# Second attention with scores and maxima in six shared groups, its scatters and gathers moved between masks, and one add moved from GpSimd to VectorE

## The chip, the cores and the metric

One core of a Trainium2 chip runs the whole program, and there is one launch. The time is the device time of an execution in microseconds. The engines are TensorE (PE in the rows), VectorE (DVE), ScalarE (ACT) and GpSimd (POOL), each with a queue that it works through in order; SyncE (SP) issues plain DMAs. Indirect gathers and scatters are issued by GpSimd.

## The reference, cut to what matters

x has 32 batches of 256 rows of 128. Two layers follow each other, each with an attention and a mixture of experts, each behind a layer norm that is scaled and shifted per batch, and each result is gated per batch and added to x. The second attention, which the change is about:

```python
h = _layernorm(x, axis=-1) * (1 + ca) + sa
q, k, v = split(h @ w_attn)                       # 16 heads of 8
att = einsum('bhqd,bhkd->bhqk', q, k) / sqrt(8)
att = where(causal, att, -inf)
y = einsum('bhqk,bhkd->bhqd', softmax(att), v)
x = x + ga * (y @ w_proj)
h = _layernorm(x, axis=-1) * (1 + cb) + sb        # then the router: top 2 of 8 experts
```

## The kernel before, in words

The work runs in four stages: first attention, first experts, second attention, second experts, and a last pass that adds the experts' result to x and stores it. x stays in SBUF (the tensor `X`). The attention stages are unrolled over steps by `steps` (L287). Step b calls pieces of work for several batches: `stage(n, work)` (L291) does `work` for batch b + n if there is such a batch. Each engine has its own `step` function, a list written out by hand, and this list is the order of its queue. Semaphores (`q[...]`, waits with `wait_ge`) tie the queues together. In the second attention (`l == 1`) a batch goes through these pieces:

- GpSimd gathers the two expert rows of every token from the first experts' result (`gather_y`, L546: four indirect DMAs), ScalarE multiplies them by the gates (`gate_y`, L694: four instructions), GpSimd adds the two, multiplies by the batch's vector and adds to x (`combine_y`, L556: three instructions). SyncE loads the vector `modG` (`front_loads`, L356) and, for the end of the attention, `modB` (`back_loads`, L365).
- VectorE takes mean and variance of the rows of two batches at once, one at the front of the attention and one at its back, and finds the inverse roots by three rounds of Newton's method (`step_roots`, L1303; `rsqrt`, L1278): a chain of small instructions, each waiting for the one before. `front_norm` and `back_norm` (L1332, L1336) apply them.
- TensorE transposes the normed rows (`transposed_h`), ScalarE scales them (`copy_h`), TensorE multiplies by the qkv weights, ScalarE copies q, k (`copy_slots`, L666: slots of 16 numbers per head, of which one holds the negative row maximum) and v.
- TensorE transposes q (`transposed_q`, L929; copied by `copy_qa`, L682) and k (`transposed_k`, L936; copied by VectorE's `copy_k`, L1368).
- *Maxima*: TensorE multiplies q by k into PSUM banks 2 and 3, in six groups of 16 or 32 small products plus two that add the causal mask. VectorE takes the row maxima of each group with one reduction (`maxima`, L1376) into the q slots. Then q is transposed again, with the maxima in its slots (`transposed_qm`, L986), and copied (`copy_qm`, L688); `clear_maxima` zeroes the slots.
- *Scores*: TensorE multiplies k by q into banks 0 and 1, six groups (two halves of the heads, three kinds each), ScalarE takes the exponential of each (`exponential`, L709), GpSimd masks its diagonal part (`mask`, L521), TensorE multiplies with v (`values`, L993).
- The output is copied, transposed, divided by the sums (`copy_o`, `transposed_o`, `back_values`), transposed and projected, gated by `back_residual` (L1404, VectorE) and added to x by `residual` (L530, GpSimd). Then come `back_norm`, `back` (L536, GpSimd, scale and shift), `transposed_h2` and `router_logits`, and for each second batch the ranking on VectorE (`compare`, `count`, `choose`, `pick`, `place_rows`) with `prefix` on TensorE. `scatter_h` (L568) sends the rows to their experts' regions with four indirect DMAs per batch.

`four_groups(b, c, m)` (L941) puts score group c of batch b and maxima group m of batch b + 1 into one run of products; the two use different rows of the array. There is one pair of banks for each, so a score group waits for the exponential of the one before, and a maxima group for the reduction of the one before (L948, L955). Step b calls it seven times: (0, None), (1, 0), (2, 1), (3, 2), (4, 3), (5, 4), (None, 5). `QTx` holds the transposed q for the maxima in one buffer, `KTf` the transposed k in two.

## Time and profile before

| | us |
|---|---|
| median of three runs | 2173.38 (2168.98 to 2173.74) |
| the profiled execution | 2178.59 |
| its span | 2176.5 |
| mean granted clock of TensorE in it | 0.916 of full |
| busy: TensorE, VectorE, GpSimd, ScalarE | 1702.1, 1278.3, 1088.1, 1056.3 |
| second attention, first gather to last prefix | about 921 to 1734 |

The profile is of one execution. Times in its timeline start at the beginning of the span. Busy time of an engine leaves out register, semaphore and DMA-issuing instructions. "Idle before" in a row is the time that the engine did nothing ahead of the instruction, with what ended it behind the arrow.

### The profile page before, as it was taken

The numbers are of one execution on the slowest core, as the hardware profiler recorded it, in microseconds if no ns is written. First come the engines' busy times: TensorE is split into PE (matmuls) and PEld (weight loads), VectorE is DVE, ScalarE is ACT, GpSimd is POOL, SyncE is SP. The second block draws the span as 40 slices with busy tenths as digits, with TensorE's granted clock in tenths as the row PEclk, the third lists the DMA queues.
The fourth block names the chain that finished last, engine by engine and source line by source line (L and its number), as shares of the span: only waits on it lengthen the run. The fifth ranks groups of instructions, "written<-read, shape, count | busy, mean of one in ns | idle before, by whom it ended". The sixth has DMA issues, their size and how long they took to land. (4 is left out here: it accounts for less than half of the span.)

```text
span 2176.5 us, 47757 instructions
## 1 busy us (share of the span) xinstructions
PE 1702.1 (78%) x16481; PEld 1220.0 (56%) x16481; DVE 1278.3 (59%) x3638; ACT 1056.3 (49%) x1771; POOL 1088.1 (50%) x1392
## 2 busy tenths in 40 slices
PE   5888888872678999748888888888888549999990
PEld 2444444441368888625555555555555338888880
DVE  6888888877911221135677777777776513333337
ACT  3999999991712222114444444444443113333336
POOL 2555555551054444234657777777765523344430
PEclk7999999995589999959999999999999569999995
DMA  1011110101056666510001111111110166666657
GB/s 51 21 36 36 36 34 29 36 26 31 0 163 183 187 185 181 134 29 15 23 26 36 35 36 36 38 37 34 38 30 26 39 165 199 198 199 197 203 177 232
DMA packets 135125, 185.88 MB, mean 85 GB/s; under 512 B 17899, under 2 KB 108015, under 8 KB 134944
## 3 DMA queue, kind: packets, MB, share of 16 engines
q1 hardware_dynamic: 116576, 148.32, 22.1%
q0 software_dynamic: 17280, 34.64, 6.7%
q8 instruction: 110, 1.80, 0.4%
q10 hardware_dynamic: 1088, 0.53, 0.2%
q14 instruction: 71, 0.58, 0.1%
HBM read 146.49 MB, written 37.85 MB: 85 GB/s over the span
## 5 line engine op out<-in xcount | busy, mean ns | idle before, releaser
L527 POOL TENSOR_SCALAR_AFFINE_SELECT probs_all<-probs_all 128x512 f32<-128x512 f32 (+1 forms) x384 | 316.7, 832 | 378.2 <-ACT probs_all L715 220.6
L1179 PE MATMUL ps<-xT,probs_all 128*128 128x256 f32 x1136 | 283.9, 393 | 40.5 <-DMA probs_all<-exp 27.1
L718 ACT ACTIVATE probs_all<-ps 128x1024 f32<-128x1024 f32 x192 | 196.5, 1023 | 225.7 <-PE ps L962 123.4
L643 POOL DMA_INDIRECT y_dram<-yo,ids x142 | 139.4, 982 | 228.9 <-issue 196.9
L1179 PEld LDWEIGHTS ps<-xT,probs_all 128*128 128x128 f32 x1136 | 207.6, 193 | 82.2 <-issue 33.5
L1653 DVE COPY xT<-ps 128x256 f32<-128x256 f32 x142 | 60.3, 424 | 316.2 <-PE ps L1167 316.2
L1203 PE MATMUL ps<-probs_all,tanh 128*128 128x128 f32 x1704 | 213.5, 275 | 1.8 <-DVE yo L1674 1.2
L1203 PEld LDWEIGHTS ps<-probs_all,tanh 128*128 128x128 f32 x1704 | 207.0, 192 | 6.0 <-issue 1.5
L1382 DVE TENSOR_REDUCE QKx<-ps 128x4 f32<-128x1024 f32 x128 | 156.8, 1225 | 79.0 <-PE ps L982 77.9
L715 ACT ACTIVATE probs_all<-tanh 128x1024 f32<-128x1024 f32 x192 | 199.1, 1077 | 0.0
L962 PE MATMUL ps<-QT,KT_all 32*128 32x256 f32 x1024 | 152.3, 413 | 59.2 <-ACT probs_all L718 31.6
L706 ACT ACTIVATE tanh<-ps 128x1024 f32<-128x1024 f32 x192 | 188.5, 1055 | 6.6 <-PE ps L913 6.6
L816 ACT ACTIVATE tanh<-ps 128x1024 f32<-128x1024 f32 x71 | 72.7, 1023 | 243.5 <-PE ps L1203 225.4
L623 POOL DMA_INDIRECT xg<-h_dram,idx x142 | 136.0, 958 | 79.6 <-POOL idx L619 55.0
L1006 PE MATMUL ps<-probs_all,Vx 128*32 128x256 f32 x2048 | 159.1, 395 | 4.8 <-POOL probs_all L527 3.0
L973 PE MATMUL ps<-KT_all,QTa 32*128 32x256 f32 x1024 | 151.1, 414 | 10.9 <-DVE QKx L1382 5.8
L552 POOL DMA_INDIRECT yin<-y_dram,slots x128 | 123.7, 967 | 66.3 <-issue 34.4
L824 ACT ACTIVATE tanh<-ps,probs_all 128x256 f32<-128x256 f32 x142 | 59.5, 470 | 184.5 <-PE ps L1179 184.5
L962 PEld LDWEIGHTS ps<-QT,KT_all 32*128 32x128 f32 x1024 | 99.0, 192 | 88.5 <-ACT probs_all L718 47.5
L1386 DVE TENSOR_REDUCE QKx<-ps 128x8 f32<-128x1024 f32 x64 | 78.4, 1226 | 109.0 <-PE ps L982 109.0
L1189 PE MATMUL ps<-oT,probs_all 128*128 128x256 f32 x568 | 134.4, 379 | 0.1
L1189 PEld LDWEIGHTS ps<-oT,probs_all 128*128 128x128 f32 x568 | 102.5, 190 | 11.3 <-issue 0.3
(278 smaller groups left out, 3543.1 us busy)
## 6 DMA issues: line engine op xcount, KB each, us to landing
probs_all<-exp SPq DMA_DIRECT2D x71, 707.0 KB, 4.3
probs_all<-exp SPq DMA_DIRECT2D x71, 512.0 KB, 4.2
modB<-mod_dram SPq DMA_DIRECT2D x64, 192.0 KB, 3.2
xg<-x_dram SPq DMA_DIRECT2D x71, 130.0 KB, 3.6
y_dram<-yo SPq DMA_DIRECT2D x71, 128.0 KB
probs_all<-y_dram SPq DMA_DIRECT2D x32, 256.0 KB, 4.0
X<-x SPq DMA_DIRECT2D x32, 128.0 KB, 3.0
h_dram<-hB SPq DMA_DIRECT2D x32, 128.0 KB, 3.2
```

The lines of the kernel that those rows point to most:

```text
L527: nc.gpsimd.affine_select(out=v, in_=v, compare_op=ALU.is_ge, fill=0.0, base=0, pattern=[[0, v.shape[1]], [1, P]], channel_multiplier=-1). ...
L643: nc.gpsimd.indirect_dma_start(out=y_dram[1][:, :], out_offset=bass.IndirectOffsetOnAxis(ids[j % 8][:, s_:s_ + 1], 0), in_=yo[j % 4][:, s_ ...
L706: nc.scalar.activation(tanh[f][:, :], ps[:, 2 * f:2 * f + 2, :].rearrange("p a b -> p (a b)"), ACT.Tanh, scale=QK_SCALE / SOFTCAP).then_in ...
L715: nc.scalar.activation(dst, tanh[f][:, :], ACT.Exp, scale=SOFTCAP).then_inc(q["exp_done"][f], 1)
L718: nc.scalar.activation(dst, ps[:, 0:2, :].rearrange("p a b -> p (a b)"), ACT.Exp, scale=QK_SCALE).then_inc(q["exp_done"][f], 1)
L962: last = nc.tensor.matmul(ps[:, i, v * S:(v + 1) * S], KTf[b.parity][rows, 2 * kind + v, 0:P], QTm[b.parity][rows, kind * S:(kind + 1) * S ...
L973: nc.tensor.matmul(ps[:, 2 + i, v * S:(v + 1) * S], QTx[rows, kind_x * S + P:(kind_x + 1) * S], KTf[x.parity][rows, 2 * kind_x + v, :], st ...
L1006: last = nc.tensor.matmul(o, v[:, 0, :], probs[f][:, first:first + S], start=f == 0 and kind == 0, stop=False)
L1179: last = nc.tensor.matmul(o[:, f * ST:(f + 1) * ST], we[j.slot(4)][:, f * P:(f + 1) * P], xT[j.phase % 2][:, :], start=True, stop=True)
L1189: last = nc.tensor.matmul(ps[:, 6, g * ST:(g + 1) * ST], we[j.slot(4)][:, at:at + P], hz[j.phase % 2][:, f * ST:(f + 1) * ST], start=f == ...
L1203: last = nc.tensor.matmul(ps[:, bank, s_ * P:(s_ + 1) * P], hid[j.phase % 2][:, h0 + f * ST + s_ * P:h0 + f * ST + (s_ + 1) * P], we[j.slo ...
L1382: ins = V.reduce_max(QKs[:, b.parity, 1, 0, 8 * kind + 4 * half:8 * kind + 4 * half + 4, HD], ps[:, 2:4, :].rearrange("p r (v n) -> p (r v ...
```

## The change

What it does, engine by engine, in the second attention (a number is the batch relative to the step):

- TensorE: `four_groups(b, c)` now always takes maxima group m = (c + 3) % 6, of batch b + 1 for c below 3 and of batch b + 2 for the others; six calls. Queue: groups 0; values 1,1 of -1; `transposed_q` 2; group 1; values 1,2 of -1; `transposed_k` 2; group 2; `transposed_o` -1; values 0,0; group 3; values 0,1; `transposed_y` -1; `transposed_qm` 1; group 4; `projection` -1; values 0,2; `transposed_h` 3; group 5; `transposed_h2` -3; both `qkv_products` 3; values 1,0; `prefix` -4; `router_logits` -3.
- `QTx` has two buffers and `KTr` four in the place of the two of `KTf`. The transposes for the scoring q have a semaphore of their own (`tqm_psum`).
- ScalarE: exponential 0,0; `copy_qa` 2; 0,1; `copy_o` -1; 0,2; 1,0; `copy_y` -1; `copy_qm` 1; 1,1; `copy_h` 3; 1,2; `copy_h2` -3; `copy_slots` 3; `gate_y` 5.
- VectorE: maxima 3 of batch 1; `compare` -4; maxima 4; `copy_k` 2; maxima 5; `back_values` -1; statistics; maxima 0 of batch 2; the roots, whose first Newton round and last two are separate pieces; maxima 1; `back_residual` -1, which now also adds to x; `count` -4; `place_rows` -5; maxima 2; `choose` -4; `front_norm` 4; `back_norm` -2; `clear_maxima` 1; `back_logits` -3; `pick` -4.
- GpSimd: `combine_y` 4; mask 0,0; `back` -3 (was -2); mask 0,1; `values` 1; `scatter_h` -7; mask 0,2; `gather_y` 5 (was 4); masks 1,0, 1,1 and 1,2. `residual` is not called.
- The steps begin one earlier, at -5. The first attention calls the roots in three pieces, in the order of before.

The changed lines (indented less than in the kernel; lines in between are left out):

```diff
-QTx = QTa[:, 0:4 * S].bitcast(f32)
+QTx = [QTa[:, i * 4 * S:(i + 1) * 4 * S].bitcast(f32) for i in range(2)]
+KTr = [KT_all[:, i * 8 * S:(i + 1) * 8 * S].bitcast(f32).rearrange("p (v n) -> p v n", v=4) for i in range(4)]
...
-           ("tq_psum", "tk_psum", "qa_ready", "k_ready", "max_psum", "max_done", "cleared",
+           ("tq_psum", "tqm_psum", "qa_ready", "k_ready", "max_psum", "max_done", "cleared",
...
-MAXIMA = ((1, 0), (1, 1), (0, 0), (0, 1), (0, 2), (1, 2))
+MAXIMA = ((0, 0), (0, 1), (0, 2), (1, 0), (1, 1), (1, 2))
...
-    for k in range(-4, NB + 7):
+    for k in range(-5, NB + 7):
...
 def tiles(eng, period, before_first, step):
...
         def step(b, stage):
-            stage(4, front_loads)
+            stage(4 + l, front_loads)
...
+                stage(4, combine_y)
...
-                stage(4, gather_y)
+                stage(-3, back)
...
+                stage(1, values)
+                stage(-7, scatter_h)
...
-                stage(1, values)
-                stage(4, combine_y)
+                stage(5, gather_y)
...
-                stage(-2, back)
...
-                stage(-1, residual)
...
-                stage(-7, scatter_h)
...
         def copy_slots(b):
-            wait(act, q["tq_psum"], b.index(2, -2))
+            wait(act, q["tqm_psum"], b.index(1, -1))
...
         def copy_qa(b):
...
-            wait(act, q["max_psum"], b.index(6, 0))
-            nc.scalar.activation(QTx, ps[:, 4, :], ACT.Copy).then_inc(q["qa_ready"], 1)
+            wait(act, q["max_psum"], b.index(6, -6))
+            nc.scalar.activation(QTx[b.parity], ps[:, 4, :], ACT.Copy).then_inc(q["qa_ready"], 1)
...
         def copy_qm(b):
-            act.wait_ge(q["tq_psum"], b.index(2, 2))
+            act.wait_ge(q["tqm_psum"], b.index(1, 1))
...
-                stage(1, copy_qa)
+                stage(2, copy_qa)
+                stage(0, exponential, 0, 1)
...
-                stage(0, exponential, 0, 1)
-                stage(2, copy_h)
...
-                stage(2, copy_slots)
+                stage(0, exponential, 1, 0)
...
-                stage(4, gate_y)
-                stage(0, exponential, 1, 0)
+                stage(1, copy_qm)
...
+                stage(3, copy_h)
+                stage(0, exponential, 1, 2)
...
-                stage(0, exponential, 1, 2)
-                stage(1, copy_qm)
+                stage(3, copy_slots)
+                stage(5, gate_y)
...
+                wait(pe, q["qk_ready"], b.index(1, -1))
...
-            wait(pe, q["qk_ready"], b.index(1, 0))
...
         def transposed_k(b):
-            pe.wait_ge(q["qkv_ready"], b.index(2, 2))
-            slots_transposed(b, 1, 5, q["tk_psum"])
-        def four_groups(b, c, m):
-            x = b.plus(1)
-            scored, maximal = c is not None and b.exists(), m is not None and x.exists()
+            slots_transposed(b, 1, 5, q["tq_psum"])
+        def four_groups(b, c):
+            m = (c + 3) % 6
+            x = b.plus(1 + c // 3)
+            scored, maximal = b.exists(), x.exists()
...
-                        last = nc.tensor.matmul(ps[:, i, v * S:(v + 1) * S], KTf[b.parity][rows, 2 * kind + v, 0:P],
+                        last = nc.tensor.matmul(ps[:, i, v * S:(v + 1) * S], KTr[b.index() % 4][rows, 2 * kind + v, 0:P],
...
-                        last = nc.tensor.matmul(ps[:, i, v * P:(v + 1) * P], KTf[b.parity][rows, v, P:S],
+                        last = nc.tensor.matmul(ps[:, i, v * P:(v + 1) * P], KTr[b.index() % 4][rows, v, P:S],
...
-                        nc.tensor.matmul(ps[:, 2 + i, v * S:(v + 1) * S], QTx[rows, kind_x * S + P:(kind_x + 1) * S],
-                                         KTf[x.parity][rows, 2 * kind_x + v, :], start=v == 0, stop=False)
+                        nc.tensor.matmul(ps[:, 2 + i, v * S:(v + 1) * S], QTx[x.parity][rows, kind_x * S + P:(kind_x + 1) * S],
+                                         KTr[x.index() % 4][rows, 2 * kind_x + v, :], start=v == 0, stop=False)
...
-                        nc.tensor.matmul(ps[:, 2 + i, v * P:(v + 1) * P], QTx[rows, (v // 2) * S:(v // 2) * S + P],
-                                         KTf[x.parity][rows, v, 0:P], start=v == 0, stop=False)
+                        nc.tensor.matmul(ps[:, 2 + i, v * P:(v + 1) * P], QTx[x.parity][rows, (v // 2) * S:(v // 2) * S + P],
+                                         KTr[x.index() % 4][rows, v, 0:P], start=v == 0, stop=False)
...
-                pe.wait_ge(q["qkv_ready"], b.index(2, 4))
-            slots_transposed(b, 0, 4, q["tq_psum"])
+                pe.wait_ge(q["qa_ready"], b.index(1, 2))
+            else:
+                wait(pe, q["qk_ready"], b.index(1, 0))
+            slots_transposed(b, 0, 4, q["tqm_psum"])
...
         def values(b, f, kind):
...
-                four_groups(b, 0, None)
-                stage(1, transposed_q)
+                four_groups(b, 0)
+                stage(-1, values, 1, 1)
+                stage(2, transposed_q)
+                four_groups(b, 1)
...
-                four_groups(b, 1, 0)
-                stage(2, transposed_h)
+                stage(2, transposed_k)
+                four_groups(b, 2)
...
-                four_groups(b, 2, 1)
-                stage(2, qkv_products, 0)
-                stage(2, qkv_products, 1)
+                four_groups(b, 3)
+                stage(0, values, 0, 1)
...
-                four_groups(b, 3, 2)
-                stage(0, values, 0, 1)
+                stage(1, transposed_qm)
+                four_groups(b, 4)
...
-                four_groups(b, 4, 3)
...
+                stage(3, transposed_h)
+                four_groups(b, 5)
...
-                four_groups(b, 5, 4)
+                stage(3, qkv_products, 0)
+                stage(3, qkv_products, 1)
...
-                four_groups(b, None, 5)
-                stage(2, transposed_k)
-                stage(0, values, 1, 1)
...
-                stage(1, transposed_qm)
...
-        for _ in range(3):
+        chain_n["n"] = n
+        newton(c, 1)
+    def newton(c, times):
+        r, v, i0, a = [roots[:, i, 0:chain_n["n"]] for i in range(4)]
+        for _ in range(times):
...
-    assert n >= 27
+    chain_n = {}
...
         def step_roots(b, part):
-            if b.index() < -3 or b.index() >= NB + 2:
+            if b.index() < -3 - l or b.index() >= NB + 2:
+                return
+            if part == 2:
+                newton(chain["r"], 2)
+                chain["r"].end()
...
-                chain["r"].end()
...
-            c = chain["r"] = Chain(dve, q["roots_dve"], ROOTS[l], lambda steps_, n_: b.index(steps_, 3 * steps_ + n_))
+            c = chain["r"] = Chain(dve, q["roots_dve"], ROOTS[l], lambda steps_, n_: b.index(steps_, (3 + l) * steps_ + n_))
...
-            if b.plus(3).exists():
-                f = b.plus(3)
+            f = b.plus(3 + l)
+            if f.exists():
...
         def copy_k(b):
-            dve.wait_ge(q["tk_psum"], b.index(1, 1))
-            wait(dve, q["score_psum"][1], b.index(3, -3))
-            V.tensor_tensor(KTf[b.parity].rearrange("p (g v) n -> p g v n", g=2),
+            dve.wait_ge(q["tq_psum"], b.index(2, 2))
+            wait(dve, q["score_psum"][1], b.index(3, -9))
+            V.tensor_tensor(KTr[b.index() % 4].rearrange("p (g v) n -> p g v n", g=2),
...
         def clear_maxima(b):
-            dve.wait_ge(q["tq_psum"], b.index(2, 2))
+            dve.wait_ge(q["tqm_psum"], b.index(1, 1))
...
         def back_values(b):
...
+            if l == 1:
+                dve.wait_ge(q["attn_ready"], b.index(1, 1))
+                xb = Xt[:, ds(b.index(S), S)]
+                V.tensor_tensor(xb, xb, attn[:, :, :].rearrange("p t c -> p (t c)"), ALU.add).then_inc(q["x1_ready"], 1)
...
         def back_logits(b):
...
+                step_roots(b, 2)
...
+                stage(1, maxima, 3, 4)
+                stage(-4, compare)
+                stage(1, maxima, 4, 5)
+                stage(2, copy_k)
+                stage(1, maxima, 5, 6)
+                stage(-1, back_values)
...
+                stage(2, maxima, 0, 1)
...
-                stage(3, front_norm)
-                stage(1, maxima, 0, 1)
-                stage(-1, back_values)
-                stage(-2, back_norm)
-                stage(1, maxima, 1, 2)
-                stage(-4, compare)
-                stage(1, maxima, 2, 3)
+                step_roots(b, 2)
+                stage(2, maxima, 1, 2)
+                stage(-1, back_residual)
...
-                stage(-1, back_residual)
-                stage(1, maxima, 3, 4)
+                stage(2, maxima, 2, 3)
...
-                stage(1, maxima, 4, 6)
-                stage(2, copy_k)
+                stage(4, front_norm)
+                stage(-2, back_norm)
+                stage(1, clear_maxima)
...
-                stage(1, clear_maxima)
```

## Rows read from the trace of the kernel before

**Rows 1.** Windows view, seven steps of the second attention: stretch and length, then each engine's busy time.

```profile
1303.15:1462.52 159.37, 134.01 (x1692) 86.16 (x1684) 117.30 (x307) 75.33 (x128) 119.24 (x147) 1.00 0.14 36
```

**Rows 2.** Timeline of ScalarE: start, duration, line; copy of the max q, steps 1 and 30.

```profile
1007.24 0.59 ACT L686 ACTIVATE QTa<-ps 128x512 f32<-128x512 f32 x1
...
1665.91 0.59 ACT L686 ACTIVATE QTa<-ps 128x512 f32<-128x512 f32 x1
```

**Rows 3.** Waits of the same seven steps: who, for whom, us in total, times, longest.

```profile
DVE QKx L1386 <- PE ps L982: 23.3, 14, 1.9
...
DVE QKx L1382 <- PE ps L982: 13.3, 18, 1.7
POOL probs_all L527 <- ACT probs_all L718: 11.5, 14, 1.6
...
POOL ycomb L562 <- ACT yin L700: 9.1, 7, 1.8
```

**Rows 4.** Timeline of TensorE in one step, idle before in brackets.

```profile
1323.66 1.13 PE L962 MATMUL ps<-QT,KT_all 32*128 32x256 f32 x8 [0.78 <-ACT QT L692]
...
1326.51 0.48 PE L962 MATMUL ps<-QT,KT_all 32*128 32x256 f32 x2 [0.55 <-ACT probs_all L718]
...
1329.57 0.38 PE L966 MATMUL ps<-QT,KT_all 32*128 32x128 f32 x2 [0.37 <-issue]
...
1330.89 1.46 PE L888 MATMUL ps<-wqkv_sb,hT 128*128 128x384 f32 x4
...
1338.59 0.38 PE L966 MATMUL ps<-QT,KT_all 32*128 32x128 f32 x2 [0.47 <-DVE QKx L1382]
...
1340.23 0.64 PE L1006 MATMUL ps<-probs_all,Vx 128*32 128x256 f32 x8
```

**Rows 5.** Timeline of VectorE in the same step and the one behind it.

```profile
1323.28 0.26 DVE L1326 BATCH_NORM_STATS2 stF<-X 128x6 f32<-128x128 f32 x1
...
1324.67 0.17 DVE L1283 TENSOR_SCALAR roots<-mvF 128x2 f32<-128x2 f32 x1
...
1326.14 0.59 DVE L1288 SCALAR_TENSOR_TENSOR roots<-roots 128x4 f32<-128x4 f32 x1
...
1327.55 0.61 DVE L1299 TENSOR_SCALAR hF<-X,mvF,roots 128x128 f32<-128x128 f32 x2
1328.19 1.23 DVE L1382 TENSOR_REDUCE QKx<-ps 128x4 f32<-128x1024 f32 x1
1329.33 0.35 DVE L1398 RECIPROCAL rec<-ps 128x32 f32<-128x32 f32 x1
...
1330.12 0.59 DVE L1299 TENSOR_SCALAR permB<-X,mvB,roots 128x128 f32<-128x128 f32 x2
...
1332.30 1.65 DVE L1433 TENSOR_TENSOR tanh<-LG 128x256 f32<-128x256 f32 x1
...
1340.34 1.23 DVE L1386 TENSOR_REDUCE QKx<-ps 128x8 f32<-128x1024 f32 x1 [1.06 <-PE ps L982]
...
1358.22 0.34 DVE L1481 TENSOR_REDUCE routes<-tanh 128x24 f32<-128x192 f32 x1
...
1359.36 0.41 DVE L1409 TENSOR_TENSOR attn<-ps,modB 128x256 f32<-128x256 f32 x1
```

**Rows 6.** Groups by line on GpSimd, seven steps: count, busy us, mean ns, idle before.

```profile
L527 POOL TENSOR_SCALAR_AFFINE_SELECT probs_all<-probs_all 128x512 f32<-128x512 f32 (+1 forms) x42 | 32.8, 789 | 13.1 <-ACT probs_all L718 11.5 <-POOL X L565 1.4
...
L534 POOL TENSOR_TENSOR X<-X,attn 128x256 f32<-128x256 f32 x7 | 5.1, 730 | 0.0
```

**Rows 7.** Timeline of GpSimd, then of ScalarE: last gather of batch 0 and its gate.

```profile
924.56 0.95 POOL L552 DMA_INDIRECT yin<-y_dram,slots  x1 [0.30 <-issue]
...
927.18 1.28 ACT L700 ACTIVATE yin<-yin,G 128x128 f32<-128x128 f32 x4 [13.71 <-DMA yin<-y_dram,slots]
```

**Rows 8.** Timeline of TensorE: first score groups of steps 0 and 31.

```profile
980.06 2.08 PE L962 MATMUL ps<-QT,KT_all 32*128 32x256 f32 x8 [0.69 <-ACT QT L692]
...
1685.93 1.93 PE L962 MATMUL ps<-QT,KT_all 32*128 32x256 f32 x8 [0.78 <-ACT QT L692]
```

## The prediction

> **What bounds the kernel now.** The window view comes first: over seven whole steps of the second attention TensorE is busy 84% of the time at a granted clock of 1.00, VectorE 74%, GpSimd 75%, ScalarE 47% [rows 1]. Nobody is full, so the step is a chain. Its length comes from one ScalarE copy that runs once a step: 658.67 us between step 1 and step 30, 29 steps, 22.7 us each [rows 2]. The waits of the same seven steps say who has slack: VectorE waits 23.3 + 13.3 us, 5.2 a step, always for max groups of TensorE; GpSimd waits 11.5 + 9.1 us, 2.9 a step [rows 3]. Thus VectorE works 17.5 us of each step and GpSimd 19.8.
>
> The order of one step then shows the chain [rows 4, 5]. There is one pair of PSUM banks for the maxima, so a group waits for the reduction before it: group at 1326.51, reduction at 1328.19 for 1.23 us (until 1329.42), next group at 1329.57. Start of a group to its reduction is 1.6 us (1.75 with the 32 small products: 1338.59 to 1340.34), the reduction 1.23, the hand back 0.15: about 3.0 per maxima group. A step has six score groups and six maxima groups, but only five are together. The sixth score group runs alone at 1323.66, after a wait for the copy of the second transposed q (0.78 idle), and holds TensorE until 1326.51; the sixth maxima group runs alone as well. The step has seven turns.
>
> **The change, part by part.**
>
> *Six turns.* Every group now carries scores and maxima. q and k slots are made a step earlier (the maxima's q gets two buffers, k four), so the first group finds its operands ready. Measured from the start of one reduction to the next (M0 to M5; kinds 0 and 1 have 16 small products, kind 2 has 32, in M2 and M5), a step is six intervals, each the longer of two paths: TensorE's (1.23 + 0.15 + 1.6 = 2.98, or 3.13 into a group of kind 2), and VectorE's (1.15 for a reduction, its pitch, and all that is queued before the next) [rows 5].
> - M3 to M4: 2.98; the comparison of the ranking stands here in every second step, 1.15 + 1.65 + 0.35 for its twin = 3.15, so 3.07 on average.
> - M4 to M5: only the k copy, as large as a reduction, twice 1.15; 3.13 by TensorE.
> - M5 to M0: 1.15 + 0.79 (reciprocal and product, 1329.33 to 1330.12) + 1.39 (statistics, 1323.28 to 1324.67) = 3.33. Over TensorE's 2.98.
> - M0 to M1: 1.15 + the rest of the inverse root, whose three Newton rounds are now two pieces but still adjacent: 2.88 from 1324.67 to 1327.55, of which 0.43 is one stretched instruction (0.59, its neighbours 0.16). Bounds 3.60 and 4.03, I take 3.8, since a stretch of this size comes in most steps, not all.
> - M1 to M2: 1.15 + gate product 0.46 with its handover + the moved add 0.40 + 1.14 of counting or placing rows (1358.22 to 1359.36) = 3.15.
> - M2 to M3: the tail. The last group takes 1.64 (1338.59 to 1340.23), qkv 1.3 (the 1.46 row less overlap) [rows 4]; second hidden transpose, values and logits about 1.45 together, an estimate as none exceeds the 0.64 of the values row; prefix 0.1 averaged. 4.5 from group to group, less 1.75, plus 1.6: 4.35. VectorE's queue there (choose, both norms, clear, logits, pick) is some 2.6 to 4, under it.
>
> Sum 3.07 + 3.13 + 3.33 + 3.8 + 3.15 + 4.35 = 20.8 us, against 22.7.
>
> *Add to x moved to VectorE.* It leaves GpSimd 0.73 a step [rows 6]. No row shows it on VectorE. The nearest are products of the same 256 columns, 0.41 [rows 5]; at worst it is met by a GpSimd instruction as the comparison is, 1.65 at 1332.30 for the 256 columns. Its floor in the sum is 0, if TensorE's path covers it. I take 0.40: when it is due, GpSimd is issuing gathers or idle, not masking. Queued behind it are the counting and M2; GpSimd's wait for the gate product goes.
>
> The Trainium skill (SBUF — State Buffer, section on SBUF's two separate sides) says that a VectorE instruction with two SBUF inputs and a GpSimd instruction that reads SBUF exclude each other for the whole instruction. The 1.65 agrees. By that rule the moved add can cost a mask's length more; that is rival C.
>
> *GpSimd's order.* It loses 0.73, so 19.1 of work. The scatters go between the second and third mask, the gathers between third and fourth. A mask is needed by TensorE two groups after its exponential, some 4 us of room, and a block of four DMA instructions takes 4 × (0.95 + 0.30) = 5.0 [rows 7]. In a 20.8 step the exponentials end at about 2.3, 5.3, 8.4, 11.5, 14.8, 18.7; combine runs 1.1 to 3.5, the scatters to 11.8, third mask to 12.9, gathers to 17.8, fourth mask to 18.4. TensorE wants the fourth after qkv at 19.7. Covered by 1.2 us; without that cover, the excess goes straight into the tail.
>
> *The gate of the gathered rows* now ends ScalarE's step, ahead of the next first exponential. A gather lands 1.67 us after its last instruction (925.51 to 927.18), the gate takes 1.28 [rows 7]. The loop combine, masks, back, scatters, gathers, landing, gate, combine: 19.1 less three masks (half of 32.8/7 = 4.7 is 2.35 [rows 6]) = 16.75, + 1.67 + 1.28 + 0.1 = 19.8. Under 20.8, by 1.0. ScalarE's own finish: qkv done 3.4 after the last group, slots copies 0.9, gate 1.28: 5.6, where the first exponential can start at 4.5 + 1.2 = 5.7. Free, just.
>
> *Other waits.* The q transposes for scoring wait for the max q copy of the next batch, made 8 us before: nothing. The hidden transposes wait for the scoring q copy, made about a group before. On SyncE the modB load waits for `back` of two batches earlier, which moved a step later (-3): it now starts some 5.5 us into the step and is used at 16. The modG load queued behind it is used in the following step. Neither shows. The first attention keeps its instructions in order: nothing.
>
> *Fill.* The pipeline is one step deeper. Gather, landing, gate and combine of the first batches are serial in both kernels. The maxima of batch 0 now spread over two steps, with three of batch 1, and nine maxima groups instead of six precede the first score group at 980.06 [rows 8]. There TensorE runs at the lower of its two levels, 1.2 GHz: eight products take 2.08 us, later 1.13 [rows 4, 8]. Three groups of about 3.5: +10, bounds +4 and +15.
>
> *Steps 0 to 30.* Before: 1685.93 - 980.06 = 705.9 [rows 8]. After: step 0 begins at the low clock, 22.8; 29 × 20.8 = 603.2; step 30 has scores alone in its last three groups (2.85 each, 1323.66 to 1326.51, not 3.4): 18.3. Sum 644.3, so -61.6.
>
> *Drain.* Step 31 has scores alone in both. The scatter of batch 24 leaves GpSimd's serial tail: -5, between 0 and -6.
>
> Total: -61.6 + 10 - 5 = -56.6. The profiled execution took 2178.6 us, the median of the runs is 2173.4, 5.2 lower; I take the difference off the median: 2116.8, told as 2116.
>
> **The rivals.**
>
> B, VectorE's surplus doesn't bind: the intervals are all TensorE's, 2.98 × 3 + 3.13 × 2 + 4.35 = 19.55. For it: VectorE has 5.2 us of waits. Against: the queue is in order and both long pieces sit in single gaps. 29 × 1.25 = 36 us less: 2080.
>
> C, VectorE and GpSimd meet more often: the add costs 1.65, or the roots are stretched as well. The add alone is then 1.25 dearer; with two thirds of that, 0.8 a step, 21.6: 2140. For it: 1.65 against 0.41. Against: the add's removal leaves GpSimd fewer instructions to meet.
>
> D, slower: the loop through GpSimd, gathers and gate takes the step over. It reaches 22.7 when the eight DMA instructions take 0.36 more each. Beyond the 29 steps the sum holds only -1.5, and the nine steps without scatters or without gathers still gain 17, so the whole kernel is slower only when the other 20 steps exceed 23.6, 0.48 more per DMA instruction. At 24.2 (0.55 more): -18.5 + 30 = +11.5, 2185. Against: the rows show 0.30 between these instructions.
>
> E, the pairing works but another wait takes its place, for example the first exponential behind the gate: 22.6 a step, 2169.
>
> **How the numbers follow.** Forecast 0.55, B 0.14, C 0.17, D 0.06, E 0.04, the rest (0.04) still faster by other sums. The likeliest is 2116, its own range 2100 to 2130. The range reaches into B and C, whose bounds are the unknown costs: 2080 to 2145. A measurement here tells 0.2% from nothing, 4.3 us. Faster 0.91, same 0.03, slower 0.06.
>
> **What the changed profile would show.** The step: copies of the max q 20.8 us apart, every reduction on VectorE behind a paired group. Waits of VectorE for max groups fall from 5.2 to some 3 us a step and vanish ahead of M0 and M1. The second q copy no longer holds a score group. GpSimd waits little, for the gate or the exponential. I am wrong if VectorE waits before M0 and M1 too (B), if the values wait for masks or the first exponential for landing rows (D, E), or if the first score group comes more than 15 us later than 980.

## The result, and the profile after

The changed kernel takes 2144.15 us (median of four runs, 2138.14 to 2149.8); beside it the kernel before took 2171.18. The ratio is 0.9865, 95% interval 0.9842 to 0.9889: about 29 us less, where 56.6 was forecast. The profiled execution took 2139.01 us (span 2137.2), 39.6 less than the one of before. Of these two executions, the one of before lies 7.4 over its median and the changed one 5.1 under its own, so the traces have 12.6 us more to share out than the medians show.

Three stretches share those 39 us. The first is the fill: the first score group of step 0 starts at 983.41 in place of 980.06 [rows 8], 3.4 later (forecast 10). The second is steps 0 to 30: 667.7 us from that group to the first of step 31, in place of 705.9, so 38.2 less (forecast 61.6). What is left, 39.3 - 38.2 + 3.4 = 4.5 us, is behind it (forecast 5). That this was gained by the change is not shown: from the first exponential of step 31 to the end it is 488.5 us before and 483.9 after, but 483.4 to 490.4 in the runs below. Only the steps fell short. Timeline of TensorE, the groups that answer to rows 8:

```profile
983.41 0.49 PE L962 MATMUL ps<-QT,KT_all 32*128 32x256 f32 x2
...
1651.15 2.08 PE L962 MATMUL ps<-QT,KT_all 32*128 32x256 f32 x8
```

The windows view of seven whole steps and the copy of the max q, in its summary by tile, answer to [rows 1, 2]:

```profile
1157.88:1307.08 149.20, 126.39 (x1686) 79.65 (x1684) 125.91 (x315) 77.62 (x127) 114.74 (x141) 1.00 0.13 39
```

```profile
L686 ACT ACTIVATE QTa<-ps x29: 597/597/597, 1007.5 to 1611.3; 128x512 f32<-128x512 f32 x29
```

A step in that window is 21.3 us; over the 28 steps between the first and last copy it is 603.8 / 28 = 21.6. VectorE is now as busy (84%) as TensorE (85%), and its busy time grew from 117.3 to 125.9 us for the same seven steps, although the change gave it seven adds of 0.43 us only, 3 us. The waits of the same window, against [rows 3] (us in total, times, longest):

```profile
POOL ycomb L563 <- ACT yin L700: 14.9, 8, 1.9
...
DVE QKx L1391 <- PE ps L982: 11.1, 10, 1.7
PE ps L966 <- DVE QKx L1391: 11.0, 14, 1.6
...
DVE QKx L1395 <- PE ps L982: 5.1, 7, 0.7
...
POOL probs_all L528 <- ACT probs_all L718: 3.0, 4, 0.7
```

VectorE waits 16.2 us for max groups, 2.3 a step, where it waited 5.2; now TensorE waits for VectorE's reductions, 1.6 at the longest in this window. GpSimd waits 14.9 us for the gate, 1.9 each time, and hardly for exponentials.

Starts of reductions, averaged over three steps of each kind without a drop of the clock (us, from the timeline of VectorE; "placing" steps have place_rows, "counting" steps count, choose and pick):

```
                 M0-M1  M1-M2  M2-M3  M3-M4  M4-M5  M5-M0   sum
forecast          3.80   3.15   4.35   3.07   3.13   3.33  20.8
after, placing    3.94   3.16   3.98   2.89   3.12   3.36  20.45
after, counting   4.48   3.50   4.84   2.87   3.12   3.36  22.16
```

The term M0 to M1 is off most: 4.21 on average, 0.41 over. The timelines of VectorE and then GpSimd in a counting step show why:

```profile
1231.50 1.23 DVE L1391 TENSOR_REDUCE QKx<-ps 128x4 f32<-128x1024 f32 x1
1232.64 0.97 DVE L1284 TENSOR_SCALAR roots<-mvF 128x2 f32<-128x2 f32 x1
1233.52 0.16 DVE L1284 TENSOR_SCALAR roots<-mvB 128x2 f32<-128x2 f32 x1
...
1237.55 0.46 DVE L1423 TENSOR_TENSOR X<-X,attn 128x256 f32<-128x256 f32 x1
1237.92 0.88 DVE L1454 TENSOR_TENSOR tanh<-tanh,earlier 128x256 f32<-128x256 f32 x1
1238.84 0.69 DVE L1457 TENSOR_REDUCE tanh<-tanh 128x32 f32<-128x512 f32 x1
```

```profile
1232.47 1.11 POOL L528 TENSOR_SCALAR_AFFINE_SELECT probs_all<-probs_all 128x1024 f32<-128x1024 f32 x1
...
1238.49 2.43 POOL L528 TENSOR_SCALAR_AFFINE_SELECT probs_all<-probs_all 128x512 f32<-128x512 f32 x3
```

The first instruction of the roots, two elements wide, takes 0.97 us beside GpSimd's third mask and ends 0.03 behind it; its twin takes 0.16. The counting's product is 0.88 beside the masks. The moved add took 0.46, close to the 0.40 taken. Over the seven steps, VectorE's durations less the shortest that the same instruction has in any run here come to 18.7 us; by the same count 13.0 in the window of [rows 1]: 1.9 us of stretch a step before, 2.7 after.

The second thing that the sum lacked is in TensorE's clock. Timelines of TensorE and of VectorE, then windows around them:

```profile
1081.99 0.44 PE L880 MATMUL ps<-identf,hF 128*128 128x128 f32 x2
1084.60 0.38 PE L966 MATMUL ps<-QT,KT_all 32*128 32x128 f32 x2 [2.16 <-DVE QKx L1391]
...
1085.42 0.49 PE L966 MATMUL ps<-QT,KT_all 32*128 32x128 f32 x2
```

```profile
1083.23 1.23 DVE L1391 TENSOR_REDUCE QKx<-ps 128x4 f32<-128x1024 f32 x1
```

```profile
1084.00:1085.20 1.20, 0.60 (x20) 0.63 (x24) 1.17 (x3) 0.00 (x0) 0.00 (x0) 1.00 0.00 0
1085.20:1088.60 3.40, 3.40 (x28) 2.11 (x22) 1.49 (x4) 1.41 (x2) 1.09 (x1) 0.51 0.00 0
1088.60:1092.00 3.40, 3.40 (x37) 1.85 (x39) 1.16 (x7) 2.30 (x7) 0.35 (x1) 0.99 0.02 5
```

TensorE idles 2.16 us for the reduction of M1, which stands behind the roots and ends at 1084.46 (M0 had started at 1078.20). It works again, and from 1085.2 the granted clock is 0.51 (1.2 GHz) for 3.4 us. Between 1000 and 1640 us there are six such drops after (one of 6.8 us), two before.

The fill shows the clock as well. Windows from the first gather to the first score group, before, after, and in the run below with VectorE's pieces spread out:

```profile
920.82:980.06 59.24, 25.32 (x104) 14.72 (x104) 21.18 (x68) 8.85 (x25) 24.31 (x29) 0.53 0.12 31
```

```profile
919.75:983.41 63.66, 31.62 (x152) 18.98 (x152) 27.19 (x88) 9.87 (x26) 28.11 (x33) 0.62 0.12 30
```

```profile
924.77:993.94 69.17, 38.54 (x152) 22.89 (x152) 27.05 (x88) 9.98 (x26) 28.12 (x33) 0.51 0.12 28
```

The same 152 products take 38.5 us at a mean granted clock of 0.51 and 31.6 at 0.62, and the fill is 5.5 us longer.

### The profile page after: what moved, and what is told of

Same layout as the page of the kernel before. It is cut to its first block and busy times, and to the rows that moved or that the text cites. A ratio compares the mean times of both kernels' runs of the same rounds, so it can differ in the third digit from the quotient of the medians.

```text
span 2137.2 us, 47781 instructions
## 1 busy us (share of the span) xinstructions
PE 1674.2 (78%) x16481; PEld 1195.0 (56%) x16481; DVE 1317.8 (62%) x3683; ACT 1066.3 (50%) x1771; POOL 1067.5 (50%) x1360
## 5 line engine op out<-in xcount | busy, mean ns | idle before, releaser
L643 POOL DMA_INDIRECT y_dram<-yo,ids x142 | 139.5, 983 | 225.9 <-issue 195.3
L1391 DVE TENSOR_REDUCE QKx<-ps 128x4 f32<-128x1024 f32 x128 | 156.8, 1225 | 69.2 <-PE ps L982 67.1
L966 PE MATMUL ps<-QT,KT_all 32*128 32x128 f32 x1024 | 77.4, 290 | 59.6 <-DVE QKx L1391 59.5
L889 PE MATMUL ps<-wqkv_sb,hT 128*128 128x384 f32 x256 | 108.2, 550 | 5.0 <-ACT hT L663 5.0
```

The costliest lines, as they stand in the source:

```text
L643: nc.gpsimd.indirect_dma_start(out=y_dram[1][:, :], out_offset=bass.IndirectOffsetOnAxis(ids[j % 8][:, s_:s_ + 1], 0), in_=yo[j % 4][:, s_ ...
L1391: ins = V.reduce_max(QKs[:, b.parity, 1, 0, 8 * kind + 4 * half:8 * kind + 4 * half + 4, HD], ps[:, 2:4, :].rearrange("p r (v n) -> p (r v ...
```

## The experiments

Theory V: with the pairing, VectorE's in-order queue sets the step, at M0 to M1, M1 to M2 and the counting tail, and GpSimd's masks beside it make it longer. Theory P: TensorE's or GpSimd's own work sets it, wherever VectorE's pieces stand. Differences in us are differences of the ratios to the kernel before, times 2173; "steps" run from one first exponential to the next. The expectations call placing steps even and counting steps odd.

**The add back on GpSimd**, between the last two masks:

```diff
-                        V.tensor_tensor(xb, xb, attn[:, :, :].rearrange("p t c -> p (t c)"), ALU.add).then_inc(q["x1_ready"], 1)
...
                         stage(0, mask, 1, 1)
+                        stage(-1, residual)
                         stage(0, mask, 1, 2)
```

> The changed kernel with the add to x back on GpSimd, between its fifth and sixth mask. Theory V (VectorE's in-order queue sets four of the six intervals, measured 21.3 us a step in the steady stretch of the changed kernel): the interval from M1 to M2 loses the add, but stops at TensorE's 3.12, so 0 in one step and 0.4 in the other: 21.1 a step, about 6 us faster in all than the changed kernel's 2144. Theory P (GpSimd's loop of scatters, gathers and gate sets the step): 0.73 longer, 22.0 a step, some 15 us slower.

2158.87 us, ratio 0.992 (0.9889 to 0.995): 12 slower than the change, 22.0 a step. V's six us of gain were wrong, and these are the numbers that P had. But the time does not lie where P puts it: placing steps stay at 20.45, M1 to M2 did shrink to 3.12 in counting steps, and their tail grew from 4.84 to 6.29, where the add and the mask behind it now run beside the choice. Timelines of VectorE, then of GpSimd:

```profile
1207.03 1.50 DVE L1464 TENSOR_TENSOR hot<-tanh,iota_f 128x64 bf16<-128x64 f32 x1
```

```profile
1205.49 1.22 POOL L528 TENSOR_SCALAR_AFFINE_SELECT probs_all<-probs_all 128x512 f32<-128x512 f32 x2
1206.68 0.72 POOL L535 TENSOR_TENSOR X<-X,attn 128x256 f32<-128x256 f32 x1
1207.36 1.08 POOL L528 TENSOR_SCALAR_AFFINE_SELECT probs_all<-probs_all 128x1024 f32<-128x1024 f32 x1
```

The choice, 0.43 us in the changed kernel, takes 1.50. Moving the add is worth 12 us, less for its 0.73 us than for what it stood beside.

**GpSimd's order as before** (the pairing and the add kept):

```diff
-                        stage(4, combine_y)
                         stage(0, mask, 0, 0)
-                        stage(-3, back)
-                        stage(0, mask, 0, 1)
-                        stage(1, values)
-                        stage(-7, scatter_h)
-                        stage(0, mask, 0, 2)
                         stage(5, gather_y)
-                        stage(0, mask, 1, 0)
-                        stage(0, mask, 1, 1)
-                        stage(0, mask, 1, 2)
+                        stage(0, mask, 0, 1)
+                        stage(0, mask, 0, 2)
+                        stage(1, values)
+                        stage(4, combine_y)
+                        stage(0, mask, 1, 0)
+                        stage(-3, back)
+                        stage(0, mask, 1, 1)
+                        stage(0, mask, 1, 2)
+                        stage(-7, scatter_h)
```

> The changed kernel with GpSimd's pieces in the order of before (gathers behind the first mask, combine behind the third, scatters last). Theory V: the combine of a batch now ends some 13 us into the step, while the statistics of that batch stand in VectorE's queue at 10, ahead of M0: VectorE waits about 3 us there, 24.5 a step, some 90 us slower than the changed kernel. If GpSimd's order does not matter beyond its sum: 21.3 a step and the same time.

2262.19 us, ratio 1.0404 (1.0382 to 1.0427). The statistics wait for the combine, M5 to M0 is 8.0 to 8.4 us once the scatters run, and the clock drops 25 times between 1000 and 1640 us. The pairing without the new order would have lost 4%: the order is what lets the pairing gain.

**One Newton round in place of three** in the second attention:

```diff
-        ROOTS = (22, 21)
+        ROOTS = (22, 15)
...
-                        newton(chain["r"], 2)
+                        if l == 0:
+                            newton(chain["r"], 2)
```

> The changed kernel with one Newton round instead of three in the second attention (this leaves out two refinements of the inverse roots there). Theory V: the interval from M0 to M1 falls from 3.95 and 4.5 to 3.0 to 3.3, 1.1 a step: 20.2 a step, 33 us faster than the changed kernel, 2111. Theory P or a bound by TensorE: 21.3 a step and no change.

2113.23 us, ratio 0.9724 (0.9706 to 0.9742), 31 less than the change. M0 to M1 fell to 2.95 and 3.30: VectorE's queue sets that interval. That the sum came out as forecast (33) is in part luck. In counting steps the tail grew from 4.84 to between 6.4 and 7.0, as the choice now stands beside three masks (1.81 us). Of the 25 us that steps 1 to 29 are shorter in the trace, 15 lie ahead of the scatters: steps 1 to 7 take 136.3 us in place of 151.5, steps 8 to 29 take 465.9 in place of 475.9.

**VectorE's pieces spread out**, nothing left out:

```diff
                         stage(1, maxima, 3, 4)
+                        stage(-5, place_rows)
...
                         stage(2, copy_k)
+                        stage(-4, count)
...
                         step_roots(b, 1)
-                        step_roots(b, 2)
                         stage(2, maxima, 1, 2)
+                        step_roots(b, 2)
                         stage(-1, back_residual)
-                        stage(-4, count)
-                        stage(-5, place_rows)
```

> The changed kernel with VectorE's same work levelled over the gaps: placing rows behind M3, counting behind the k copy, the last two Newton rounds behind M1. Theory V: intervals 2.9, 3.12 (3.4 with counting), 3.35, 3.0 to 3.3, 3.2, then 4.0 or 4.84: 20.3 a step, 30 us faster than the changed kernel, about 2114. Theory P: 21.3 a step and no change. Theory C (only drops of TensorE's clock separate the forecast from the result): the steady step stays at 21.3 and the time moves with the number of drops only.

2111.26 us, ratio 0.9711 (0.9692 to 0.973), 33 less than the change, with all of the work done. Placing steps are 19.8, counting steps 22.0, with 6.4 in the tail. Steps 1 to 7 are 13.9 us shorter than in the change, steps 8 to 29 are 14.9 shorter, in the trace of the longest of its four executions (2119.56).

**Two extra products at one place, then at the other** (of 128x256 elements, 0.42 us each):

```diff
                         stage(2, copy_k)
+                        stage(0, extra)
```

> Two extra products of 128x256 elements (about 0.4 us each, as the add) in every step behind VectorE's copy of k, where VectorE waits 1.6 us a step for the next scores. Theory V (only VectorE's queue around M0, M1 and the tail binds): no change, steps 21.3, 2140 to 2150 us. If VectorE's whole work were the bound: +0.8 us a step, 2170.

2145.1 us, ratio 0.9862 (0.9835 to 0.9889): nothing.

```diff
                         step_roots(b, 2)
+                        stage(0, extra)
                         stage(2, maxima, 1, 2)
```

> The same two extra products behind the roots, ahead of the reduction of M1. Theory V: each step is longer by the whole 0.8 us, to 22.1, +25 us, 2169. If GpSimd's loop or the DMAs set the step: no change, 2144.

2184.41 us, ratio 1.0045 (1.0027 to 1.0062): 39 slower than the change. M0 to M1 is 4.86 and 5.21, longer by 0.92 and 0.73, as V had it (25 us over 31 steps); 20 drops of the clock in place of six come with the rest. The same 0.8 us of VectorE's work costs nothing in one gap of the queue and more than itself in another. P falls.

**The third mask ahead of the scatters**:

```diff
-                        stage(-7, scatter_h)
                         stage(0, mask, 0, 2)
+                        stage(-7, scatter_h)
                         stage(5, gather_y)
```

> GpSimd's third mask ahead of the four scatters instead of behind them, so that it no longer runs beside the first instruction of the roots. If the stretch of that instruction (0.16 to 0.97 us on odd steps) is what made M0 to M1 4.5 there: that interval falls to 3.9, about -0.3 us a step on average, 2135. If the roots are long for another reason: no change, 2144. If the gathers, now no earlier, become late: nothing either, as they lie behind both.

2154.72 us, ratio 0.9912 (0.9891 to 0.9933): 10 slower, though M0 to M1 did fall to 3.70 in both kinds of step and the first roots instruction to 0.16. Timeline of VectorE, then GpSimd:

```profile
1214.80 0.16 DVE L1284 TENSOR_SCALAR roots<-mvF 128x2 f32<-128x2 f32 x1
...
1221.62 1.30 DVE L1305 TENSOR_SCALAR hF<-X,mvF,roots 128x128 f32<-128x128 f32 x2
1222.96 1.84 DVE L1305 TENSOR_SCALAR hB<-X,mvB,roots 128x128 f32<-128x128 f32 x2
```

```profile
1222.19 2.26 POOL L528 TENSOR_SCALAR_AFFINE_SELECT probs_all<-probs_all 128x512 f32<-128x512 f32 x3
```

The stretch is moved, not removed: eight DMA instructions in a row put three masks beside the normalizations of the tail (0.59 us a pair elsewhere), which is now 5.0 and 6.8, and TensorE's products wait six times for masks in 150 us (1157 to 1307), 5.7 us in all, where none waited so in the changed kernel. The prediction had 1.2 us of cover for the fourth mask; with the third mask first it is gone.

**The last two rounds behind M1, alone**:

```diff
                         step_roots(b, 1)
-                        step_roots(b, 2)
                         stage(2, maxima, 1, 2)
+                        step_roots(b, 2)
```

> The last two rounds of the roots (six short instructions, 0.9 us) behind M1 instead of ahead of it, nothing else. Theory V, by intervals: M0 to M1 falls from 3.9 and 4.5 to 3.0 and 3.5; M1 to M2 grows from 3.2 and 3.5 to 3.6 and 4.5, as in odd steps the counting and placing lie there too: even steps 0.5 shorter, odd ones even, 0.25 a step, 2136 us. If only the sum of VectorE's work counts, or if GpSimd's loop: no change, 2144.

2155.67 us, ratio 0.9901 (0.9875 to 0.9928): 8 slower, forecast 8 faster. The interval overlaps the change's, so the 8 are hardly clear of noise; that nothing was gained is. Steps 1 to 7 are 12.0 us shorter in the trace, steps 8 to 29 are 31.1 longer. M0 to M1 is 2.95 in most steps, as V said, but once the scatters run M1 to M2 is 5.91 and 6.75 in most steps, in place of 3.6 and 4.5. Timelines of VectorE, GpSimd and TensorE:

```profile
1182.93 0.42 DVE L1423 TENSOR_TENSOR X<-X,attn 128x256 f32<-128x256 f32 x1
1183.28 2.96 DVE L1454 TENSOR_TENSOR tanh<-tanh,earlier 128x256 f32<-128x256 f32 x1
```

```profile
1183.69 2.26 POOL L528 TENSOR_SCALAR_AFFINE_SELECT probs_all<-probs_all 128x512 f32<-128x512 f32 x3
```

```profile
1188.82 0.26 PE L1060 MATMUL ps<-hot,before 128*128 128x96 bf16 x1 [3.39 <-DVE hot L1469]
```

The counting's product (0.42 us where no mask is near) now meets all three masks, ends 0.29 behind the last, and TensorE idles 3.39 us for the choice behind it. In placing steps the conversion of the places (`place_rows`) meets them and takes 2.32. My intervals were sums of undisturbed durations; where an instruction stands against the masks counts for more.

**The add at one column** (the other 255 are left out):

```diff
-                        V.tensor_tensor(xb, xb, attn[:, :, :].rearrange("p t c -> p (t c)"), ALU.add).then_inc(q["x1_ready"], 1)
+                        V.tensor_tensor(xb[:, 0:1], xb[:, 0:1], attn[:, :, :].rearrange("p t c -> p (t c)")[:, 0:1], ALU.add).then_inc(q["x1_ready"], 1)
```

> VectorE adds one column of the gated projection to x in place of 256 in the second attention: the add, apart from its issue and waits, is left out (the output lacks it). Its 0.42 us lie between M1 and M2, which are 3.16 apart on even steps (2.96 is TensorE's path) and 3.50 on odd ones. Theory V: 0.2 and 0.4 less, 0.3 a step, 2135 us. If the add on VectorE cost what its move was feared to (1.65): -0.8 a step or more, 2120. If it is off the path: no change, 2144.

2144.42 us, ratio 0.9849 (0.9823 to 0.9876): not to be told from the change. Counting steps without a drop did become shorter, from 22.16 to 21.42; placing steps stayed at 20.47. But ten of the steps 1 to 29 have a drop of the clock where six had, and are 22.8 to 23.9 long.

**Three orders on top of the spread-out one.** First the pick out of the tail:

```diff
                         stage(1, maxima, 3, 4)
+                        stage(-5, pick)
                         stage(-5, place_rows)
...
-                        stage(-4, pick)
```

> As the run with VectorE's queue levelled (2111.3), and the pick moved out of the tail of the odd step to behind the first reduction of the next one. If the tail of the odd step (6.4 us from M2 to M3) is what holds it: 5.0 there, steps 20.2 on average, 2095. If GpSimd's loop (19.9 from combine to combine, plus its waits of 1.0 for the combined rows) holds it: within 5 us of 2111.

2100.53 us, ratio 0.9657 (0.9635 to 0.9678). The counting tail fell from 6.4 to 5.5. What is left there is the choice, 1.79 us beside masks from 1222.69 to 1224.95 (timeline of VectorE):

```profile
1223.25 1.79 DVE L1467 TENSOR_TENSOR hot<-tanh,iota_f 128x64 bf16<-128x64 f32 x1
```

Then the choice ahead of M2 as well:

```diff
                         stage(-1, back_residual)
+                        stage(-4, choose)
                         stage(2, maxima, 2, 3)
-                        stage(-4, choose)
```

> As the run with the pick moved out of the tail (2100.5), and the choice ahead of the reduction of M2 instead of behind it. If the choice in the odd step's tail (5.46 us from M2 to M3 against 4.01 on even steps) is what is left of VectorE's queue there: the tail falls to 4.0 to 4.3 and M1 to M2 grows from 3.1 to 3.6 or so, odd steps 20.3, 2085 to 2090 us. If GpSimd's loop (even steps 19.8) or the two masks beside VectorE hold both parities: within 5 us of 2100. If M1 to M2 grows by more than the tail shrinks: 2110.

2099.64 us, ratio 0.9642 (0.9616 to 0.9668). Most counting steps are 20.2 to 20.7, near the 20.3 expected, placing steps 19.9 in place of 19.8. Between the first exponentials of steps 1 and 30 the trace has 584.0 us in place of 589.5, but the first exponential itself comes 4.9 us later (994.08, 989.19), and the time is the same. TensorE is busy 90% of seven steps (windows view):

```profile
1155.60:1297.60 142.00, 127.66 (x1689) 79.40 (x1686) 127.52 (x312) 78.07 (x127) 114.87 (x140) 1.00 0.14 40
```

Last, the gathers ahead of the scatters:

```diff
+                        stage(5, gather_y)
+                        stage(0, mask, 0, 2)
                         stage(-7, scatter_h)
-                        stage(0, mask, 0, 2)
-                        stage(5, gather_y)
```

> As the run with the choice earlier too (2099.6), and on GpSimd the four gathers change places with the four scatters: gathers behind the values, then the third mask, then the scatters. The loop combine, masks, back, gathers, landing, gate, combine is shorter by about 6 us (four scatters and a mask), from 19.9 to 14. If that loop binds (steps 19.9 to 20.3): the steps fall towards TensorE's own 19.55, 0.4 less each, about 2090. If VectorE's stretched instructions and the masks do: steps unchanged, within 4 us of 2100. If the gate, now earlier on ScalarE, gets ahead of an exponential and holds TensorE: slower, 2110 or more.

2100.13 us, ratio 0.9646 (0.9614 to 0.9678), steps as they were: the loop through gathers and gate does not bind, though its worked length, 19.8, was near the step. What holds most steps 0.3 to 0.8 us over TensorE's 19.55 stays open. These three beat both kernels, by 3.5% and some 2%.

## Why the prediction was half right

- *Six turns, paired*: right. The reductions stand behind paired groups, VectorE does not wait ahead of M0, M1 and M2, and its waits fell to 2.3 a step (forecast 3).
- *M5 to M0, M4 to M5, M3 to M4*: 3.36, 3.12 and 2.88 against 3.33, 3.13 and 3.07.
- *M0 to M1* is the term that failed: 3.8 taken with bounds of 3.60 and 4.03, measured 3.94 and 4.48 (5.03 in the steps before the scatters start, where two masks run beside the rounds). The prediction had one stretched instruction of 0.43; it did not place GpSimd's third mask against VectorE's timeline, though it worked out when each ran. The runs with one round (M0 to M1 2.95 and 3.30) and with the third mask elsewhere (3.70 in both) show both parts, the queue and the stretch.
- *M1 to M2* 3.16 and 3.50 against 3.15, *M2 to M3* 3.98 and 4.84 against 4.35: right for the placing steps, short for the counting ones, again by stretched instructions (counting 0.88, pick 0.76). An average over both kinds hid this.
- *The add*: 0.42 to 0.46 as taken. By the run with one column it costs a counting step 0.7 us, but nothing that shows in the kernel's time. Its leaving GpSimd gave 12 us, which the prediction did not price.
- *GpSimd's order, the gate*: GpSimd's wait for the gate grew from 1.3 to 1.9 us a step, and by the last run it does not set the step; the order is indispensable (1.0404 without it).
- *Fill*: +3.4 to the first score group against +10, under the lower bound of 4 (4.4 from the first gather, which is itself 1.07 us earlier); to the first exponential it is 4.7 (982.18 to 986.92), as the gate and a table load, 1.3 us each, now stand ahead of it. The low clock had ended by then: the pair of score products takes 0.49 there. The forecast priced three groups at the low clock, and that premise failed, not their number: at 0.51 the same 152 products take 9.9 us more than before, in the profiled execution of the changed kernel, at 0.62, 4.4. The runs with the add on GpSimd and with the choice earlier have 0.51 and 69.0 and 69.1 us, the others 63.6 to 65.9. Which of these the executions without a trace resemble is not known.
- *What no term held*: the drops of the clock. Between the first exponentials of steps 1 and 30 lie 627.4 us, 29 steps of 21.6, 24.2 us over 29 × 20.8. The six with a drop are 139.5 together, 14.7 over; the other 23 are 21.2 each, 9.5 over. Step 0 was 19.5, 3.3 under its 22.8, as it did not begin at the low clock, and step 30 was 19.5, 1.2 over: 22.1 in all of the 23 missing.

So the mechanism was right and its size was not. The 2144 us lie outside the forecast's own range, 2100 to 2130, and less than 1 us inside the wide one, 2080 to 2145, which was drawn to take in B and C; the profiled execution was also helped by the clock in the fill, 5.5 us beside the run that had it low throughout. Of the rivals, C (2140) had the mechanism of the shortfall, in the half "or the roots are stretched as well": 0.8 us more a step that VectorE and GpSimd meet, as the two counts of stretch show (1.9 and 2.7). Its price for the add, 1.65, was wrong. It had 0.17, because the argument against it counted GpSimd's instructions, one fewer, and not where they stand. B needed VectorE's surplus not to bind; D and E needed a loop or a gate that binds, and the last run shows, at steps of 20 us, that it does not.

The Trainium skill (SBUF — State Buffer, section "SBUF: two separate sides") has the lock between VectorE and GpSimd also for a VectorE instruction in a two-port mode, not only for one with two SBUF inputs, which was all that the prediction used. The trace agrees for both as far as durations go: 0.97 us for a TENSOR_SCALAR with one source (no row shows in which mode it ran), 2.96 for a product of two. In who goes first it does not: the page gives the ports to whichever starts first, and the record of that product begins 0.41 us ahead of the masks. By the whole rule the roots' first instruction could meet the 1.1 us of the third mask: an estimate of 3.60 + 1.1 - 0.16 = 4.5 as the upper bound of M0 to M1 in place of 4.03; 4.48 was measured in counting steps, and 5.03 where two masks are met.

## What to carry to other kernels

Write the queues of two engines that stretch each other on one time axis before summing either: the same 0.8 us on VectorE cost 0 in one gap and 39 us of kernel in another, and moving six short instructions by one place gained nothing where undisturbed durations promised 8. When a chain is paired and an engine rises to 84%, ask which gaps of its queue are full; the change left some 45 us that were collected only by a better order of VectorE's queue. Count steps of both kinds apart where work alternates. And price a fill at both levels of the clock: the same fill took 63.6 us in one run and 69.2 in another.

## What was not expected of the hardware

VectorE's element-wise instructions with all their sources in SBUF can be held by the GpSimd compute instructions that they meet, however short they are themselves: 0.16 became 0.97 beside a mask until 1233.58, and 0.42 became 2.96 beside three masks, although its record began 0.41 us ahead of them. Reductions are not: of the 128 in the changed kernel between 1000 and 1640 us that overlapped a GpSimd compute instruction, from SBUF (0.69 at 1238.84) and from PSUM alike, none was longer than its shortest by more than 0.03. Nor are element-wise instructions with a source in PSUM: the k copy was 0.02 longer at most in 29 such overlaps. And 117 TENSOR_TENSOR that overlapped only a GpSimd DMA instruction were 0.01 longer on average, 0.05 at most.

TensorE's clock fell to 1.2 GHz for 3.4 or 6.8 us at a time (once each 17.1 in the runs with one column and with the queue levelled), mostly behind single idle times. Between 1000 and 1640 us, without the low stretch of 79 us and more in which the stage ends:

```
                             idle times over 1.3 us   drops
before                                            0       2
after                                            21       6
add on GpSimd                                    27       6
GpSimd's order as before                         25      25
one round                                         5       4
rounds behind M1                                 17       9
extra behind the k copy                          21       9
extra behind the roots                           28      20
third mask first                                 19       6
one-column add                                   23      10
queue levelled                                   10       1
pick later                                        2       0
choice earlier                                    2       1
gathers ahead of scatters                         1       1
```

In the changed kernel, with one column and in the two runs with extra products all of these idle times are waits for the reduction of M1, with GpSimd's order as before for that of M0, elsewhere in the main for M1 and M3 (M2, M3 and the choice in the run with the rounds behind M1). Many of them and many drops go together, and the kernels in which TensorE is busiest (89 to 90% of seven steps) have hardly any drop. The share alone does not tell: TensorE is busy 84% before, 85% after. It is a count over runs, not a rule: the kernel before has two drops without such a time, and 15 of the 21 in the changed kernel brought none. That two of its four runs are 10 us longer than the other two, at mean clocks of 0.909 and 0.910 against 0.915 and 0.916, would fit a different number of drops; their traces are not there to count.
